# A seven-product matrix stage: new order of products, five weight buffers, two norm buffers, tiles turned ahead into DRAM, and a batched tail

**Profile.** The page is one execution under the profiler, slowest core; times in us unless marked ns, Lnnn a source line. Parts: engine busy times, 40 slices in busy tenths (PEclk is TensorE's granted clock), DMA queues, the critical chain, the costliest instruction groups (busy, mean ns, idle before and its releaser), DMA issues.

```text
span 3339.4 us, 68738 instructions; the slowest of 8 cores (3299.7 to 3339.4 us)
## 1 busy us (share of the span) xinstructions
PE 3058.7 (92%) x25136; PEld 2291.6 (69%) x25264; DVE 2210.3 (66%) x4893; ACT 1075.7 (32%) x1758; POOL 131.9 (4%) x254
## 2 busy tenths in 40 slices
PE   2999999999999999969999988998799998999990
PEld 1655555555555555548888877887788887888880
DVE  5845666666666666666455676776667765777775
ACT  2535666666666666530000012222112220000004
POOL 1000000000000000000000000000000000001100
PEclk8999999999999999988899999999899999999995
DMA  9908667667666766862333656778656769466677
GB/s 167 153 12 113 92 97 109 96 96 109 94 97 90 104 91 91 110 179 81 95 107 102 184 169 166 211 207 204 167 161 199 205 191 210 135 197 211 208 250 292
DMA packets 197320, 488.32 MB, mean 146 GB/s; under 512 B 79936, under 2 KB 148544, under 8 KB 162112
## 3 DMA queue, kind: packets, MB, share of 16 engines
q0 software_dynamic: 29664, 228.75, 39.3%
q1 hardware_dynamic: 167328, 255.16, 24.9%
HBM read 495.54 MB, written 185.60 MB: 204 GB/s over the span
## 4 chain that ended last, share of the span: by engine, by line
PE 73%; DVE 10%; DMA 8%; DVEq 3%; issue 3%; ACT 2%; SPq 0%; ACTq 0%; POOLq 0%
PE pb L672 34%; PE pb L526 27%; PE pb L614 5%; DVE stx L884 3%; PE pb L598 2%; DMA s_yn<-XREG 2%; DMA XREG<-xin 2%; DVE BIG L1065 1%; PE pb L692 1%; DMA BIG<-s_yn 1%; DMA XREG<-ss_in 1%; ACT XREG L865 1%; PE pb L592 1%; PE pb L624 1%; PE pb L594 1%
## 5 line engine op out<-in xcount | busy, mean ns | idle before, releaser
L672 PE MATMUL pb<-WREG,BIG 128*128 128x256 bf16 x9152 | 1059.2, 278 | 46.4 <-DVE WREG L1024 29.7
L526 PE MATMUL pb<-BIG,WREG 128*128 128x512 bf16 x4256 | 1089.0, 381 | 9.3 <-DMA WREG<-wq 4.3
L672 PEld LDWEIGHTS pb<-WREG,BIG 128*128 128x128 bf16 x9152 | 910.9, 100 | 170.3 <-issue 49.4
L526 PEld LDWEIGHTS pb<-BIG,WREG 128*128 128x128 bf16 x4256 | 397.2, 98 | 342.7 <-issue 11.0
L672 PE MATMUL pb<-BIG 128*128 128x256 bf16 x5120 | 586.4, 275 | 0.0
L672 PEld LDWEIGHTS pb<-BIG 128*128 128x128 bf16 x5120 | 505.6, 99 | 63.0 <-issue 0.3
L788 ACT ACTIVATE WREG<-pb 128x512 bf16<-128x512 f32 x704 | 415.3, 599 | 294.6 <-PE pb L598 186.5
L811 ACT COPY XREG<-pb 128x512 f32<-128x512 f32 x128 | 73.7, 584 | 958.1 <-PE pb L672 531.7
L614 PEld LDWEIGHTS pb<-XREG,WREG 128*128 128x128 bf16 x3072 | 220.3, 98 | 114.8 <-issue 4.6
L798 ACT COPY XREG<-pb 128x387 f32<-128x387 f32 x512 | 246.6, 482 | 152.0 <-PE pb L614 147.4
L614 PE MATMUL pb<-XREG,WREG 128*128 128x129 bf16 x3072 | 263.5, 221 | 4.1 <-ACT WREG L788 1.2
(11 more groups left out here) (141 smaller groups left out, 2590.3 us busy)
## 6 DMA issues: line engine op xcount, KB each, us to landing
WREG<-s_w SPq DMA_DIRECT2D x88, 1024.0 KB, 7.2
BIG<-s_w SPq DMA_DIRECT2D x40, 1024.0 KB, 6.6
WREG<-wq POOLq DMA_DIRECT2D x32, 1024.0 KB, 11.1
s_w<-wo POOLq DMA_DIRECT2D x32, 1024.0 KB, 26.8
s_w<-wb POOLq DMA_DIRECT2D x32, 1024.0 KB, 26.7
BIG<-xin POOLq DMA_DIRECT2D x20, 1024.0 KB, 61.1
s_at<-WREG SPq DMA_DIRECT2D x128, 128.0 KB, 10.5
s_a<-XREG SPq DMA_DIRECT2D x128, 128.0 KB, 6.6
```

The lines of the kernel that those rows point to most:

```text
L526: mm = pe.matmul(bank[:], lhs[:, kt * 128:kt * 128 + 128], BT[:, x0:x0 + 4, kt * 128:kt * 128 + 128], start=(kt == 0), stop=(kt == KT - 1))
L672: mm = pe.matmul(out, a[:, k, 128 * tt:128 * tt + 128], b[:, 256 * k:256 * k + 256], start=(k == 0), stop=(k == 15 and not moe))
```

**Timings so far.**

| what | value |
|---|---|
| median of 3 runs | 3332.34 us (3330.79 to 3335.61) |
| profiled execution, time | 3340.95 us |
| its span, slowest core (6) | 3339.4 us; other cores 3299.7 to 3323.9 us |
| PE / PEld busy | 3058.7 us (92%) / 2291.6 us (69%) |
| DVE / ACT / POOL busy | 2210.3 us (66%) / 1075.7 us (32%) / 131.9 us (4%) |
| chain that ended last | PE 73%, DVE 10%, DMA 8%, DVEq 3%, issue 3%, ACT 2% |
| matmuls of the seven products (L672) | 9152 with both operands named, 5120 with BIG alone: 1059.2 + 586.4 us |
| HBM | read 495.54 MB, written 185.60 MB |

**Computes.**

```python
x = x + layernorm(attn(layernorm(x), Wq, Wk, Wv, Wo))   # x: 2 x 8192 x 4096, 32 heads of 128, one K and V head
x = x + layernorm(ffn(layernorm(x)))
# attn: sliding windows of 512 every 256, sigmoid weights, blended, then out @ Wo.T
# ffn:
base = x @ W_base.T + b_base                             # 4096 x 4096
gate = softmax(x @ W_gate.T); thr = 0.125 * sigmoid(x @ W_thr + b_thr)   # 8 experts
w = relu(gate - thr); w = w / sum(w)
return base + 2 * einsum('nd,erd,ne,eor->no', x, A_w, w, B_w)            # rank 16
```

**Patch.** The products of a chunk run in the order 5 3 2 1 7 4 6 (the last chunk 5 3 1 7 4 2 6). Sums of weight blocks 3 and 1 share one buffer `t`, so five buffers serve; loads of the next chunk's weights move to positions 3 to 6. ScalarE copies product 2 out of PSUM in all chunks, and the sums on VectorE follow the new order. The freed buffer becomes a second norm buffer. Each normalized tile of 128 rows is read back from `s_yn` with two transposing DMAs into `TS`, written to `s_yt`, and later loaded plainly. Gate weights are cast to bf16 in DRAM beforehand; the second gate moves ahead of the next group. The heads in `s_at` lie in another order. In the tail the row statistics are taken four tiles at a time, and tiles 4 to 7 are added by TensorE (two identity products into PSUM) and copied out by ScalarE. The core of the diff:

```diff
-PO = [5, 3, 1, 7, 4, 6, 2]
-JD = {3: 0, 1: 1, 7: 2, 4: 3, 6: 4, 2: 5}
-JA = {5: 0, 3: 1, 4: 2}
+PO = [5, 3, 2, 1, 7, 4, 6]
+PO_LAST = [5, 3, 1, 7, 4, 2, 6]
 NCP = 32
 
 AM = [{5: 4, 3: 0, 1: 5, 7: 1, 6: 3, 4: 2, 2: 6}]
 for _ in range(3):
     m = AM[-1]
-    AM.append({3: m[5], 7: m[3], 4: m[1], 6: m[7], 5: m[4], 1: m[6], 2: m[2]})
-
-BR = [dict(s22=0, s12=1, n1=4, s11=5, n2=2, s21=3)]
+    AM.append({3: m[5], 7: m[3], 5: m[2], 4: m[1], 6: m[7], 2: m[4], 1: m[6]})
+
+BR = [dict(s22=0, s12=1, s11=4, s21=3, t=2)]
 for _ in range(NCP - 1):
     m = BR[-1]
-    BR.append(dict(s22=m["n1"], s12=m["n2"], n1=m["s22"], s11=m["s21"], s21=m["s12"], n2=m["s11"]))
-B_OF = {5: "s22", 3: "n1", 1: "n2", 7: "s22", 4: "s21", 6: "s12", 2: "s11"}
-NORM_AT = [6, 11, 17, 23, 28, 34, 40, 46]
+    BR.append(dict(s22=m["t"], s12=m["s11"], t=m["s22"], s11=m["s21"], s21=m["s12"]))
+NORM_AT = [4, 10, 15, 21, 26, 32, 37, 43]
 FIN_AT = [6 + 3 * u for u in range(16)]
+
+
+def order(C):
+    return PO_LAST if C == NCP - 1 else PO
+
+
+def b_slot(C, code):
+    if code == 1 and C == NCP - 1:
+        return 5
+    return BR[C][{5: "s22", 3: "t", 1: "t", 7: "s22", 4: "s21", 6: "s12", 2: "s11"}[code]]
...
-        NA = XREG[:, 10240:14336]
+        NA = [XREG[:, 10240:14336], BIG[:, 61440:65536]]
...
-            def at_load(n, unit, k0, k1, q0):
+            def at_load(n, unit, k0, k1, i):
                 kb = int(n[1]) - 1
-                sp.dma_start(
-                    out=FA[unit][:, k0:k1, :],
-                    in_=s_at.ap()[2 * k0 + kb:2 * k1 + kb - 1:2, :, q0:q0 + 512].transpose([1, 0, 2])
-                ).then_inc(a_ld[n], 16)
-
-            def yn_load(n, unit, r0):
+                sp.dma_start(out=FA[unit][:, k0:k1, :],
+                             in_=s_at.ap()[i, kb, :, k0:k1, :]).then_inc(a_ld[n], 16)
+
+            def yn_load(n, unit, t0):
                 kb = int(n[1]) - 1
-                sp.dma_start_transpose(
-                    out=FA[unit], in_=s_yn.ap()[r0:r0 + 512, 2048 * kb:2048 * kb + 2048]
-                ).then_inc(a_ld[n], 16)
+                sp.dma_start(out=FF[unit].rearrange("p (t c) -> p t c", t=4),
+                             in_=s_yt.ap()[t0:t0 + 4, kb].transpose([1, 0, 2])).then_inc(a_ld[n], 16)
...
+            def turn_load(v, kb):
+                m = 2 * v + 1 - kb
+                if kb == 1:
+                    sp.wait_ge(yn_st, 16 * (v + 1))
+                if m >= 1:
+                    sp.wait_ge(ts_st, 16 * m)
+                sp.dma_start_transpose(
+                    out=TS3, in_=s_yn.ap()[128 * v:128 * v + 128, 2048 * kb:2048 * kb + 2048]
+                ).then_inc(ts_ld, 16)
+
+            def turn_store(v, kb):
+                sp.wait_ge(ts_ld, 16 * (2 * v + 2 - kb))
+                sp.dma_start(out=s_yt.ap()[v, kb], in_=TS).then_inc(ts_st, 16)
...
-                    if C + 1 < NCP and p in (1, 2, 4, 5):
-                        b_load(C + 1, {1: "s22", 2: "s12", 4: "s11", 5: "s21"}[p])
-                    if last and hs < 3 and p < 4:
-                        a_load(hs + 1, ("11", "12", "22", "21")[p])
-                    if last and hs == 3:
-                        tail_load(p)
-                    if C < NCP - 1 and p == 4:
+                    if C + 1 < NCP and p in (3, 5, 6):
+                        b_load(C + 1, {3: "s22", 5: "s11", 6: "s21"}[p])
+                    if C + 1 < NCP and p == 4:
+                        sp.wait_ge(bf_dv, 5 * C + 5)
+                        b_load(C + 1, "s12")
+                    if last and hs < 3 and p in (0, 1, 3, 4):
+                        a_load(hs + 1, {0: "11", 1: "12", 3: "22", 4: "21"}[p])
...
+                    if hs in (1, 2):
+                        for r, n0 in enumerate(NORM_AT):
+                            if n0 + 5 <= 7 * (C % 8) + p <= n0 + 8:
+                                step = 7 * (C % 8) + p - n0 - 5
+                                (turn_store if step % 2 else turn_load)(8 * (hs - 1) + r, 1 - step // 2)
...
+            for q in range(4):
+                added_store(0, q)
+            for k in range(4, 8):
+                for q in range(4):
+                    summed_store(k, q)
+                    if k < 7:
+                        added_store(k - 3, q)
...
             def norm_io(v):
-                if v >= 1:
-                    gp.wait_ge(yn_st, 16 * v)
-                gp.dma_start(out=NX2, in_=xin.ap()[v]).then_inc(nx_ld, 16)
                 gp.wait_ge(y_dv, v + 1)
-                gp.dma_start(out=s_y.ap()[v], in_=NX2).then_inc(y_st, 16)
+                gp.dma_start(out=s_y.ap()[v], in_=NA[v % 2]).then_inc(y_st[v % 2], 16)
                 if v % 8 < 7:
-                    a_in(v + 1)
+                    x_in(v + 1)
                 gp.wait_ge(yn_ac, v + 1)
-                gp.dma_start(out=s_yn.ap()[128 * v:128 * v + 128], in_=NX2).then_inc(yn_st, 16)
-
-            def a_in(v):
-                gp.wait_ge(a_st[v % 8], 16 * 8 * (v // 8 + 1))
-                gp.dma_start(out=NA, in_=s_a.ap()[v]).then_inc(na_ld, 16)
-
-            gp.wait_ge(e_dv, e_cnt(7, 2, 1))
+                gp.dma_start(out=s_yn.ap()[128 * v:128 * v + 128], in_=NA[v % 2]).then_inc(yn_st, 16)
+                if v % 8 < 6:
+                    a_in(v + 2)
+
+            gp.wait_ge(e_dv, e_cnt(7, 6, 1))
             for g in range(2):
                 if g == 1:
                     gp.wait_ge(t3_ac, 2)
                 a_in(8 * g)
+                x_in(8 * g)
+                a_in(8 * g + 1)
                 for v in range(8 * g, 8 * g + 8):
                     norm_io(v)
                 gp.wait_ge(yn_st, 16 * 8 * (g + 1))
-                gp.dma_start(out=WAG, in_=wag.ap()).then_inc(wag_ld, 16)
+                gp.wait_ge(pc_ld, 16 * 67)
+                gp.dma_start(out=WAG, in_=s_wag.ap()).then_inc(wag_ld, 16)
...
                         turn_hw(2 * hs - 1)
-                    if c == 0 and hs >= 2 and p == 0:
-                        gate(hs, 1)
-                    if c == 0 and hs >= 2 and p == 2:
+                        gate(hs + 1, 1)
+                    if c == 0 and hs >= 2 and p == 1:
                         turn_hw(2 * hs - 2)
+            pe.wait_ge(e_dv, e_cnt(NCP - 1, 6, 1))
+            for o in range(32):
+                k, q = 4 + o // 8, o % 8
+                if q == 0:
+                    pe.wait_ge(fs_dv, k - 3)
+                if o >= 8:
+                    pe.wait_ge(ev_ac, o - 7)
+                ft = tail_f(k)[:, 512 * q:512 * q + 512] if q < 7 else AST[k]
+                pe.matmul(pb[o % 8][:], ident[:], ft, start=True, stop=False)
+                pe.matmul(pb[o % 8][:], ident[:], tail_y(k)[:, 512 * q:512 * q + 512],
+                          start=False, stop=True).then_inc(id_pe, 1)
...
+            def tail_sqrt(b):
+                ac.wait_ge(mv_dv, 4 + b)
+                ac.activation(sd8[:, 4 * b:4 * b + 4], mv[:, 4 * b:4 * b + 4, 1:2].squeeze(2), AF.Sqrt,
                               bias=eps_sb[:]).then_inc(sd_ac, 1)
-                ac.wait_ge(rs_dv, tt + 1)
+
+            tail_sqrt(0)
+            ac.wait_ge(rs_dv, 1)
+            for tt in range(4):
                 ac.wait_ge(tl_ld[tt], 32)
                 ac.activation(tail_f(tt), tail_f(tt), AF.Identity, scale=rs8[:, tt:tt + 1],
                               bias=nm8[:, tt:tt + 1])
                 ac.activation(AST[tt], AST[tt], AF.Identity, scale=rs8[:, tt:tt + 1],
                               bias=nm8[:, tt:tt + 1]).then_inc(ft_ac, 1)
+            tail_sqrt(1)
+            for o in range(32):
+                ac.wait_ge(id_pe, o + 1)
+                if o >= 12 and o % 2 == 0:
+                    ac.wait_ge(pt_st[(o // 2) % 6], 16 * (o // 12))
+                ac.copy(OP6[(o // 2) % 6][:, 512 * (o % 2):512 * (o % 2) + 512], pb[o % 8][:]).then_inc(ev_ac, 1)
...
                     v.wait_ge(b_ld["s22"], 16 * (C + 1))
                     v.wait_ge(b_ld["s12"], 16 * (C + 1))
                     if C >= 1:
-                        v.wait_ge(c_pe, done(C - 1, 3))
-                    op = v.tensor_tensor(BS[r["n1"]], s12, s22, op=OP.subtract)
+                        v.wait_ge(c_pe, done(C - 1, 4))
+                    op = v.tensor_tensor(BS[r["t"]], s12, s22, op=OP.subtract)
                 elif code == 1:
                     v.wait_ge(b_ld["s11"], 16 * (C + 1))
-                    if C >= 1:
-                        v.wait_ge(c_pe, done(C - 1, 6))
-                    op = v.tensor_tensor(BS[r["n2"]], s11, s22, op=OP.add)
+                    if C < NCP - 1:
+                        v.wait_ge(c_pe, done(C, 1))
+                    op = v.tensor_tensor(BS[b_slot(C, 1)], s11, s22, op=OP.add)
...
                 if part == 1:
                     v.wait_ge(nt_ac, vt + 1)
                     v.wait_ge(nx_ld, 16 * (vt + 1))
-                    v.tensor_tensor(NX2, NX2, NA, op=OP.add).then_inc(y_dv, 1)
+                    v.tensor_tensor(NA[vt % 2], NX2, NA[vt % 2], op=OP.add).then_inc(y_dv, 1)
```

(185 more changed lines are left out.)

154 lines of the change are left out of this document (85 added, 69 removed).

**Outcome.** The changed kernel took 3625.26 us (median of 4 runs, 3550.79 to 3862.15), against 3333.98 for the kernel before (4 runs). The profiled execution has a span of 3549.2 us on its slowest core, 209.8 more than before.

The account below looks back on a forecast made before the run. TensorE was taken to set the product stage's pace, so only idle time and the tail could shrink: 3332 - 59 - 14 - 5 - 20 + 16 = 3250 us, range 3220 to 3298.

Parts of the forecast that it names:

- new waits of TensorE: Product stage: later weight loads sharing the sync queue with small transposes, and less slack for VectorE, add +16 us.
- the strongest way to slower: Sync queue: all 32 transposes outlast a weight load's slack, 160 us of new waits, about 3394 us; slower overall 0.04.
- The tail: After the last matmul, 76 us: with the output-buffer wait cut, output binds and 56 us remain, -20.
- The named waits: Between products: the sum held by x's load, a group start's transposing load and gate weights all go, -59 us.
- the 98 of the prediction's gains: Whole kernel: the 98 us removed, from terms of -59, -14, -5 and -20.
- The opening reading: Seven-product stage: TensorE sets the pace, and the two big product lines alone hold most of the chain of waits.
- Slower matmuls after a stall: Product stage: matmuls run slower behind a long stall, some 3 us each; with five stalls gone, -14 us.
- the estimate for 0.9 of the DMA engines: Tail: the 16.8 MB of output would take an estimated 49 us with 0.9 of the DMA engines busy.

**Why the prediction was wrong.**

The forecast was 3250 us, 2.5% faster; the kernel became 6.6% slower. The step that failed is the sum's term for new waits of TensorE, put at 16 us.

**Main cause.** The small block of the expert term (128 x 512, 128 KB) went from two buffers to one, and its load stands at the end of a chunk, behind the chunk's last product and four stores that wait for VectorE. The next chunk's program waits for it ahead of its first matmul. TensorE idles 227.8 us for it at 14 chunk starts, all of the last two groups but the first of each, and restarts at nearly half the rate each time (3.48 to 3.57 us for 16 matmuls against 1.91). In the fourth group the granted clock was 0.83 to 0.90 in the six 50 us windows that hold such a stall and its restart, 0.97 in the two that share one, and 0.97 and 0.99 in the two without. With that one load moved to the chunk's middle, right behind the last product that reads the block, and all else as changed, the span fell from 3549.2 to 3330.4 us, 219 less, and the ratio to the kernel before from 1.0659 to 1.0048, some 204 us. Put alone into the kernel before, the single buffer cost 4.8% (3.3 to 6.4%; 159 us of span). The prediction weighed the loads of 1 MB of weights and never the small blocks, though the slack of this one had gone from a chunk of 51 us to less than nothing. The block of biases, made single by the same change, still holds VectorE for 86.5 us where only the first load is moved; TensorE's waits that follow come to 27.4 us. No run moved that load.

**Second cause.** Turning tiles ahead was named as the strongest way to slower, at 160 us of new waits: the mechanism was right, and it was left out of the sum but for a share of 16. Undoing it alone took 107 us off the changed kernel's span, and 87 off the one with the small block moved (3330.4 to 3243.3); by the ratios it is 3.5 points, some 117 us, both times. Most of that is the transposing itself: with plain loads of as many bytes in its place, cores 4 to 7 fell from 3313.9 to 3246.8 us (medians). A transposing load of 128 x 2048 holds the sync queue for 4.8 us (median) while it is issued, a plain one for 0.32, and lands after 11.2 us, not 6.7; the store behind it waits in the same queue (163.7 us in 28 waits, with the small block moved), and the next chunk's weights wait behind both. The Trainium skill, "DMA: Bandwidth & Descriptors", section "Latency and other measured facts", gives 261 GB/s as the effective rate of one kernel's DMA transposes with a non-contiguous middle dimension. Here 512 KB in 11.2 us is 47 GB/s, counted from issue to landing and beside other traffic, which is not the same measure; for a load of this size in this kernel the measured time decides. The Trainium skill, "DMA: Bandwidth & Descriptors", section "DMA Transpose (X-bar)", says that the plain DMA transpose can be issued only from SyncE's or ScalarE's queue; no run here tried another queue.

**What held, and what held by luck.** The tail was put at -20: on the slowest core it went from 76.0 to 55.5 us (start of the last product matmul to the end), with 0.96 of the DMA engines busy against 0.75 before. That the size fits is in part luck: the median over the eight cores went from 78.9 to 63.3, and with the small block loaded in time and the turning undone the slowest core's tail is 66.3. The changed kernel's slowest core runs its tail later than the others; whether that made it shorter was not tested. The named waits were put at -59: the load of x that had held VectorE in front of a weight sum, the transposing load at a group's start and the gate weights went from 29.7 + 17.0 + 12.6 to 7.0 + 3.0 + 0, -49. With the small block loaded in time and the turning undone, the kernel took 3242.95 us, 3.0% less than before (0.9653 to 0.974), within the predicted range for the whole change. Its gain, some 101 us, is near the 98 of the prediction's gains, but not by its terms: on the slowest cores the three named waits fell by 36 us there (to 15.9 + 7.2 + 0) and the tail by 10, and the rest was not traced to a cause. In the changed kernel the gains were buried by 279 us of new waits on the slowest core (227.8 for the small block, 51.0 for weights), of which the sum held 16. The opening reading, that two product lines hold most of the chain of waits, was also loose: the line of the seven products holds 34% of it, and the second line, with 27%, belongs to the stage before.

**Slower matmuls after a stall** were entered as a gain of 14 us. In the changed kernel the term has the other sign: 14 new stalls, each with some 2.5 us of slower matmuls behind it (3.57 and 2.60 us for the first two sets of 16 against 1.91 each), an estimated 35 us. Part of this is hidden in the comparison of the profiled cores by the start of the stage, where that of before had a granted clock of 0.92 over 1480 to 1980 us and that of after 0.99:

```profile
1480.00:1980.00 500.00, 475.01 (x4079) 411.71 (x4081) 297.38 (x320) 43.33 (x71) 1.10 (x2) 0.92 0.40 124
```

```profile
1480.00:1980.00 500.00, 487.25 (x4458) 435.20 (x4458) 324.77 (x355) 52.33 (x77) 4.83 (x9) 0.99 0.45 142
```

The first is before, the second after: 379 more matmuls (x4458 against x4079) in the same 500 us. Cores 6 and 7 of before alone were so low (0.92 and 0.91); its other six had 0.97 and 4260 to 4290 matmuls, against 0.99 and 4401 to 4459 on all eight after. Why the clock differed there was not tested.

**What to carry to other kernels.**

When a change frees space by making a double buffer single, take every such buffer, however small its load, and write down when its last reader ends, what stands ahead of its load in the queue, and when the next reader starts: 128 KB cost 204 to 219 us here because that gap was negative at 14 of 16 chunk starts. Put a load as early as its last reader allows, and not behind stores that wait for results. In a queue that feeds the main engine, price each transposing load, and each store that waits for one, by the time that it holds up the loads behind it: 32 of each cost 3.5% here, net of what they saved at a group's start.

**What the runs showed that was not expected.**

The two costs add. By the spans they are 219 us for the small block and 107 for the turning, 306 for both together (3549.2 to 3243.3); by the ratios, 6.1 and 3.5 points, and 9.6 for both. In the tail of the profiled core the DMA engines moved 384 GB/s as a mean over 54 us (20.75 MB, 16.8 of them output), where the estimate for 0.9 of the DMA engines had been some 340. On core 2 of the same execution it was 310 GB/s over 67 us, and 340 over 65 us on the slowest core of the kernel with the small block loaded in time and the turning undone, at 0.94 and 0.97 of the engines: a share of busy time did not fix the rate.
